# Decoder of four layers on eight cores: the attention-weighted sum over the memory in seven 64-column blocks instead of eight

### What does this kernel compute?

```python
x = x + _L1_xattn_ref(_layernorm(x, axis=-1), ctx_768, ...)   # ctx_768: (32, 1500, 96); L3 likewise

def _L1_xattn_ref(x, context, Wq, Wk, Wv, Wo, bo):            # HEADS 8, DIM_HEAD 64
    q = (x @ Wq).reshape(B, Nq, HEADS, DIM_HEAD)
    k = (context @ Wk).reshape(B, context.shape[1], HEADS, DIM_HEAD)
    v = (context @ Wv).reshape(B, context.shape[1], HEADS, DIM_HEAD)
    sim = jnp.einsum('bihd,bjhd->bhij', q, k) * SCALE
    attn = jax.nn.softmax(sim, axis=-1)
    out = jnp.einsum('bhij,bjhd->bihd', attn, v)
    return out.reshape(B, Nq, HEADS * DIM_HEAD) @ Wo + bo
```

### What was edited?

The 448 exponential columns are now taken as seven blocks of 64 side by side, in place of eight that begin every 56 columns and overlap by 8. Six blocks (three pairs `k`) are computed for every chunk. The seventh is computed once per chunk as well, but for two chunks at once after the odd one: the even chunk's in partitions 0 to 63, the odd chunk's in partitions 64 to 127. The two halves are partial sums. VectorE adds the two softmax sums (two copies across the halves, one addition and a reciprocal of its own), and TensorE adds the two halves as it turns the mix, by a matmul with `fold` (two identities of 64 under one another) in place of the fourth transpose. The score tile loses its 8 spare columns, and so the fill of them.

```diff
--- before.py
+++ after.py
@@ -1925,7 +1925,8 @@
     R = H * S
     G, RG = R // P, P
     RING, EXPS = 4, 6
-    SIDE, BLOCKS = 64, H // 2
+    SIDE = 64
+    WHOLE, BLOCKS = R // (2 * SIDE), R // (2 * SIDE) + 1
     MIX, SHIFTS, QUERIES, LAST = RING, RING + 1, RING + 2, RING + 3
     PAIRS = LC // 2
     CE = LC // EXPS
@@ -1933,22 +1934,24 @@
     HALF = H // 2
     q_high, q_low = (sb(f"{name}_{n}", [DC, 2, TB, H, S], F32R) for n in ("q_high", "q_low"))
     k_high, k_low = (sb(f"{name}_{n}", [DC, 2, LC, LP], F32R) for n in ("k_high", "k_low"))
-    sc = sb(f"{name}_sc", [LP, 2, LC, R + SIDE - S])
+    sc = sb(f"{name}_sc", [LP, 2, LC, R])
     top = sb(f"{name}_top", [LP, 2, R])
     negmax, diag = sb(f"{name}_negmax", [RG, 2, G]), sb(f"{name}_diag", [RG, 2, G, RG], F32R)
     ones_r = sb(f"{name}_ones_r", [128, 128], F32R)
     over_sum, on = sb(f"{name}_over_sum", [128, 2, BLOCKS]), sb(f"{name}_on", [128, 2, BLOCKS, DC])
+    shared, fold = sb(f"{name}_shared", [128, 2]), sb(f"{name}_fold", [128, SIDE])
     oT = sb(f"{name}_oT", [DC + 1, H, TB, S])
     TURN_AT, SHIFT_AT = 4, 8
     more = lambda n: n < g.B
     queries_of = lambda a, n: a[:, n // TB % 2, n % TB, :, :].rearrange("p h t -> p (h t)")
     half_of = lambda a, m: a[:, m // 2 % 2, :, HALF * (m % 2):HALF * (m % 2) + HALF, :]
     made_queries = lambda: g.ps[0:DC, QUERIES, 0:HALF * TB * S].rearrange("p (h b t) -> p b h t", h=HALF, b=TB)
+    side = lambda j: slice(SIDE * j, SIDE * j + SIDE)
     mixed_of = g.ps[:, MIX, :].rearrange("p (k d) -> p k d", k=BLOCKS)
     turned_mix = g.ps[0:DC, LAST, :]
     with stage(nc, name, *[f"context_{u}" for u in range(CONTEXTS)], "keys_0", "keys_1", "set", "q", "q_high", "q_low",
                "k_high", "k_low", "scores", "copied", "pair_max", "joined", "top_turned", "negmax", "diag",
-               "minus_max", "shifted", "probs", "mixed", "inverse", "normal_o", "o_turned", "o_kept", "projected",
+               "minus_max", "shifted", "probs", "mixed", "summed", "inverse", "normal_o", "o_turned", "o_kept", "projected",
                "added") as (block, s):
         context = [s[f"context_{u}"] for u in range(CONTEXTS)]
 
@@ -2025,12 +2028,18 @@
                         pe.wait_ge(s["normal_o"], n)
                 if c % CE == 0:
                     pe.wait_ge(s["probs"], EXPS * n + c // CE + 1)
-                for k in range(BLOCKS):
+                for k in range(WHOLE):
                     for j in range(2):
-                        at = (2 * k + j) * S
-                        last = nc.tensor.matmul(mixed_of[SIDE * j:SIDE * j + SIDE, k, 0:DC + 1],
-                                                sc[:, n % 2, c, at:at + SIDE], tok[:, n % CONTEXTS, c, :],
-                                                start=(c == 0 and k == 0), stop=(c == LC - 1), skip_group_check=True)
+                        at = (2 * k + j) * SIDE
+                        last = nc.tensor.matmul(mixed_of[side(j), k, 0:DC + 1], sc[:, n % 2, c, at:at + SIDE],
+                                                tok[:, n % CONTEXTS, c, :], start=(c == 0 and k == 0),
+                                                stop=(c == LC - 1), skip_group_check=True)
+                if c % 2 == 1:
+                    for j in range(2):
+                        last = nc.tensor.matmul(mixed_of[side(j), WHOLE, 0:DC + 1],
+                                                sc[:, n % 2, c - 1 + j, 2 * WHOLE * SIDE:R],
+                                                tok[:, n % CONTEXTS, c - 1 + j, :], start=False, stop=(c == LC - 1),
+                                                skip_group_check=True)
                 if c == LC - 1:
                     last.then_inc(s["mixed"], 1)
 
@@ -2040,9 +2049,10 @@
 
                     pe.wait_ge(s["o_kept"], n)
                     pe.wait_ge(s["added"], n // TB)
-                for k in range(BLOCKS):
-                    last = nc.tensor.transpose(turned_mix[:, k * 128:(k + 1) * 128], on[:, n % 2, k, :], g.ident[:])
-                last.then_inc(s["o_turned"], 1)
+                for k in range(WHOLE):
+                    nc.tensor.transpose(turned_mix[:, k * 128:(k + 1) * 128], on[:, n % 2, k, :], g.ident[:])
+                nc.tensor.matmul(turned_mix[:, WHOLE * 128:R], on[:, n % 2, WHOLE, :], fold[:], start=True, stop=True)\
+                    .then_inc(s["o_turned"], 1)
 
             def project(t):
                 pe.wait_ge(s["o_kept"], TB * t + TB)
@@ -2070,7 +2080,7 @@
                 if n > 0 and n % TB == 0:
                     project(n // TB - 1)
 
-            pe.wait_ge(s["set"], 3)
+            pe.wait_ge(s["set"], 4)
             queries(0)
             queries(1)
             for c in range(LC):
@@ -2102,7 +2112,8 @@
             link = in_order(pool, s["set"])
             link(nc.gpsimd.tensor_copy(ones_r[:], g.ones[:]))
             link(nc.gpsimd.memset(oT[DC:DC + 1, :, :, :], 1.0))
-            link(nc.gpsimd.memset(sc[:, :, :, R:], 1.0))
+            for j in range(2):
+                link(nc.gpsimd.tensor_copy(fold[side(j), :], g.ident[side(j), side(j)]))
             low_keys(0)
             low_keys(1)
             diagonal(0)
@@ -2143,7 +2154,7 @@
 
                     act.wait_ge(s["projected"], n // TB)
                 nc.scalar.copy(oT[0:DC, :, n % TB, :],
-                               turned_mix.rearrange("p (h t) -> p h t", h=H)[:, :, 0:S]).then_inc(s["o_kept"], 1)
+                               turned_mix[:, 0:R].rearrange("p (h t) -> p h t", h=H)).then_inc(s["o_kept"], 1)
 
             def late_exponentials(n, c):
                 if EARLY < EXPS and c % (LC // (EXPS - EARLY)) == 1:
@@ -2207,8 +2218,16 @@
 
             def normalize_mix(n):
                 dve.wait_ge(s["mixed"], n + 1)
-                nc.vector.reciprocal(over_sum[:, n % 2, :], mixed_of[:, :, DC]).then_inc(s["inverse"], 1)
-                dve.wait_ge(s["inverse"], n + 1)
+                for j in range(2):
+                    nc.vector.tensor_copy(shared[side(j), 0:1], mixed_of[side(1 - j), WHOLE, DC:DC + 1])\
+                        .then_inc(s["summed"], 1)
+                nc.vector.reciprocal(over_sum[:, n % 2, 0:WHOLE], mixed_of[:, 0:WHOLE, DC]).then_inc(s["inverse"], 1)
+                dve.wait_ge(s["summed"], 3 * n + 2)
+                nc.vector.tensor_tensor(shared[:, 1:2], shared[:, 0:1], mixed_of[:, WHOLE, DC:DC + 1], ALU.add)\
+                    .then_inc(s["summed"], 1)
+                dve.wait_ge(s["summed"], 3 * n + 3)
+                nc.vector.reciprocal(over_sum[:, n % 2, WHOLE:BLOCKS], shared[:, 1:2]).then_inc(s["inverse"], 1)
+                dve.wait_ge(s["inverse"], 2 * n + 2)
                 if n > 1:
 
                     dve.wait_ge(s["o_turned"], n - 1)
```

### What does the profiler show before the change?

One profiled execution on the slowest core, in us unless ns is written; L12 is line 12 of the kernel. 1 busy time (PEld: TensorE's weight loads), 2 busy tenths in 40 slices (PEclk: granted clock), 3 DMA queues, 4 the chain that ended last, 5 costly groups with the idle time before them and its releaser, 6 DMA issues. The chain is left out here.

```text
span 2109.6 us, 41841 instructions; the slowest of 8 cores (2089.2 to 2109.6 us)
## 1 busy us (share of the span) xinstructions
PE 1702.7 (81%) x16696; PEld 1398.3 (66%) x16696; DVE 1249.3 (59%) x2516; ACT 999.2 (47%) x1765; POOL 691.1 (33%) x591
## 2 busy tenths in 40 slices
PE   4989669979899697899999999999576545336696
PEld 2656447758799596788888888888455424325584
DVE  2676567633777574676776766766212299534363
ACT  2544236637688342666766766766222122112351
POOL 4390178827888332122122222221101012111210
PEclk9999779988999896899999999999768676556597
DMA  2000023202111002111221211211300210000300
GB/s 62 2 2 2 22 109 131 104 11 86 52 60 36 6 1 60 47 59 55 67 58 55 68 58 56 67 58 34 86 0 8 60 35 17 0 11 10 84 24 19
DMA packets 49178, 93.94 MB, mean 45 GB/s; under 512 B 12949, under 2 KB 31904, under 8 KB 48986
## 3 DMA queue, kind: packets, MB, share of 16 engines
q1 hardware_dynamic: 37202, 84.83, 12.8%
q10 hardware_dynamic: 11784, 6.45, 1.2%
HBM read 91.06 MB, written 0.20 MB: 43 GB/s over the span
## 5 line engine op out<-in xcount | busy, mean ns | idle before, releaser
L2138 ACT ACTIVATE x_sc<-x_sc 125x896 f32<-125x896 f32 x216 | 207.0, 958 | 246.3 <-DVE x_sc L2206 241.3
L2031 PE MATMUL ps<-x_tok,x_sc 125*64 125x97 f32 x6912 | 314.2, 249 | 0.0
L2031 PEld LDWEIGHTS ps<-x_tok,x_sc 125*64 125x64 f32 x6912 | 294.4, 137 | 17.8 <-issue 14.3
L2206 DVE TENSOR_TENSOR x_sc<-x_sc,ps 125x896 f32<-125x896 f32 x216 | 218.7, 1081 | 73.6 <-PE ps L2012 73.6
L2099 POOL TENSOR_TENSOR x_diag<-ident,x_negmax 112x448 fp32r<-112x448 f32 x36 | 33.6, 933 | 552.4 <-DVE x_negmax L2198 552.4
L2133 ACT COPY x_sc<-ps 125x448 f32<-125x448 f32 x432 | 201.8, 556 | 11.4 <-PE ps L1999 9.3
L1997 PE MATMUL ps<-x_q_high,x_k_high 96*125 96x448 f32 x432 | 171.0, 396 | 23.9 <-ACT x_sc L2133 21.4
L2189 DVE TENSOR_TENSOR x_top<-x_top,x_sc 125x896 f32<-125x896 f32 x144 | 157.3, 1092 | 20.6 <-ACT x_sc L2133 5.9
L1464 POOL TENSOR_TENSOR f_h_low<-f_h,f_h_high 128x448 fp32r<-128x448 f32 x128 | 154.0, 1227 | 37.8 <-ACT f_h_high L1500 36.1
L1999 PE MATMUL ps<-x_q_high,x_k_low 96*125 96x448 f32 x432 | 163.6, 379 | 0.0
L1998 PE MATMUL ps<-x_q_low,x_k_high 96*125 96x448 f32 x432 | 163.4, 378 | 0.0
(11 more groups left out here) (510 smaller groups left out, 3862.1 us busy)
## 6 DMA issues: line engine op xcount, KB each, us to landing
x_tok<-in_ctx SPq DMA_DIRECT2D x36, 568.4 KB
x_kT<-in_ctxT SPq DMA_DIRECT2D x36, 562.5 KB
x_raw<-in_ctx SPq DMA_DIRECT2D x32, 568.4 KB
f_gates<-gate_rows SPq DMA_DIRECT2D x8, 896.0 KB
f_w<-in_L_ffn_ew SPq DMA_DIRECT2D x12, 256.0 KB
f_raw<-in_L_ffn_WfcT SPq DMA_DIRECT2D x10, 256.0 KB
f_raw<-in_L_ffn_WprojT SPq DMA_DIRECT2D x10, 256.0 KB
x_top_tok<-in_ctx SPq DMA_DIRECT2D x4, 568.4 KB
```

The costliest lines, as they stand in the source:

```text
L2031: last = nc.tensor.matmul(mixed_of[SIDE * j:SIDE * j + SIDE, k, 0:DC + 1], sc[:, n % 2, c, at:at + SIDE], tok[:, n % CONTEXTS, c, :], star ...
L2138: nc.scalar.activation(part, part, ACT.Exp).then_inc(s["probs"], 1)
L2206: nc.vector.tensor_tensor(part, part, under(g.ps[0:LP, SHIFTS, 0:R], CE), ALU.add).then_inc(s["shifted"], 1)
```

### What were the times without the change?

| | |
|---|---|
| median of 3 runs | 2132.5 us (2110.31 to 2272.47) |
| profiled execution: time, span of its slowest core | 2111.36 us, 2109.6 us (core 2) |
| spans of the 8 cores | 2089.2 to 2109.6 us |
| PE, PEld, DVE, ACT, POOL busy | 81%, 66%, 59%, 47%, 33% of the span |

### What was predicted before the run?

The prediction took TensorE to bound the kernel where the change acts. It summed 39.3 - 3 - 2 = 34 us of gain and, from a profiled 2111 us and a median of 2132.5, expected 2080 us, range 2063 to 2108.

### Faster or slower?

Run time went down by 1.3%.

| | before | changed |
|---|---|---|
| median | 2199.93 us (4 runs, 2110.31 to 2272.47) | 2088.09 us (4 runs, 2083.39 to 2119.8) |
| profiled execution: time, span of its slowest core | 2111.36 us, 2109.6 us | 2085.44 us, 2083.7 us |
| ratio to the kernel before | | 0.9871, 95% interval 0.9824 to 0.9917 |

The change makes the kernel faster by 1.3%, about 27 us.

The account below looks back on a forecast made before the run.

Parts of the forecast that it names:

- TensorE is the bound (98 of 100 us busy at a clock of 1.00): Layer 1's cross attention: TensorE's matmuls are busy 98.03 of 100 us, VectorE 70.69 and ScalarE 64.56, so TensorE bounds it.
- The two halves of the shared pair run side by side, though they take different memory rows: Mix, seventh block: its two half-width matmuls should run at the same time, as the other pairs do.
- The mix costs 8.73 us a sequence, and loses 1.09: Mix on TensorE: 48 pairs a sequence become 42, saving 1.09 us of 8.73, at most 39.3 us in all.
- The folding matmul costs what its transpose did: Turn of the mix on TensorE: the matmul with fold costs about the same as the transpose it replaces.
- In every second step 0.2 us turns into wait for ScalarE: Fifth score chunk, steps without a projection between: about 0.2 us of saving becomes wait for ScalarE, 3 us in all.
- VectorE's longer division fits in its idle time: VectorE's softmax division: four more tiny operations, some 0.8 us, fall into the 0.90 us idle before its first maximum.
- the rival in which VectorE's delay reaches TensorE: Longer division pushes the maxima past TensorE's turn, 0.5 us a sequence; part of a 2134 us case, no separate chance given.
- the one in which the shared halves run one after another: Shared pair's halves run serially, 6 x 0.18 us a sequence, eating the gain; part of a 2134 us case, no separate chance.
- At the layers' ends the last division lies open, 1 to 2 us together: End of each layer: the last softmax division is not hidden and costs 1 to 2 us together.
- Sum 34 us, 1.6%: Whole kernel: 39.3 us removed, less 3 for waits and 2 for the layers' ends, gives 34 us or 1.6%.
- 2080 us, from a profiled 2111 us and a median of 2132.5: Whole kernel: expected time 2080 us, range 2063 to 2108, from two times of the kernel before.
- A change within 2%: Whole kernel: chance 0.82 of staying within 2%, since 2% lies above the 39.3 us that can be removed.

### Why was the prediction right in its mechanism, and which of its terms failed?

The main cause of the measured outcome, a ratio of 0.987 or 27 us less, is that one eighth of the mix's matmuls is gone from a stage that TensorE paces: 42 pairs of half-width blocks a sequence in place of 48. With the changed kernel's layout, fold and division kept, but the seventh block's pair issued at every chunk again, the steps of layer 1 went back to 19.77 and 19.97 us (19.71 and 19.92 before, 18.94 and 18.97 changed), and with five more pairs left out they fell on to 18.27 us. So it is the count of matmuls, and not the 64-column stride or the shorter score rows.

- *TensorE is the bound (98 of 100 us busy at a clock of 1.00).* Right. The gain is in the steps: 26.1 us in layer 1's 31 steps and 2.4 us in layer 3's three, of which the stretches before and behind the steps gave 0.7 back.
- *The two halves of the shared pair run side by side, though they take different memory rows.* Right: in the changed kernel's trace the instructions of a shared pair start in twos, 7 to 8 ns apart, and take 247 ns each, as those of the other pairs do; the pair at 1127.20 us is followed by the next block at 1127.37, 0.17 us later. The whole mix takes 7.47 us for 42 pairs, 0.178 us a pair, where 8.47 us were taken for 48, 0.176 a pair. The Trainium skill (TensorE: Matmul & The Clock Gate, Part 3: Packing small matmuls) says that matmuls in different tiles of the array run at the same time; the trace agrees, for tiles whose streamed operands differ as well.
- *The mix costs 8.73 us a sequence, and loses 1.09.* The share of one eighth was right, but this term failed in its size, and it is the largest miss of the sum. The 8.73 us are the line's busy time, which counts the run-out of its last matmuls beside the first ones of the next line. By the starts of the instructions the mix took 8.47 us and lost 1.00. Over 36 sequences that is 36 us, not 39.3.
- *The folding matmul costs what its transpose did.* Nearly: with the seventh pair back at every chunk, the steps were 0.06 us longer than before, 2 us in all, which the sum left out. By starts half of it lies in the turn (0.44 to 0.47 us) and half in the matmuls of the queries right behind it (0.86 to 0.89).
- *In every second step 0.2 us turns into wait for ScalarE.* Right, and its size too: 0.77 us came through in the steps without a projection, 0.94 in those with one, so 0.17 us were lost, 2.6 us in all. The cause was the one named, ScalarE's copy behind four exponentials. With three ahead of it and not four, these steps fell from 18.94 to 18.06 us and the kernel to 2065.74 us. What was missed is that GpSimd's low half of the keys, 3.39 us long and started behind the diagonal, becomes a wait of its own at the first score chunk (0.37 us). It costs nothing beside ScalarE's: with the low keys made first, the wait was gone and the usual step stayed at 18.94 us.
- *VectorE's longer division fits in its idle time.* Right within the steps: it grew by 0.62 us, the idle 0.90 us went to 0.16, and without the longer division the steps stayed at 18.93 and 18.98 us. The joined maximum still ends 1.23 us before TensorE turns it (1.64 before), so the rival in which VectorE's delay reaches TensorE did not occur, nor did the one in which the shared halves run one after another.
- *At the layers' ends the last division lies open, 1 to 2 us together.* This step failed. Two divisions lie open at the end of each layer, not one. TensorE's wait for the first went from 2.96 to 3.87 us and for the second from 0.88 to 1.49 us, on every core and in both layers, so 1.52 us a layer and 3.0 us together. With one plain reciprocal and one multiplication in place of the longer division, the waits are 3.13 and 0.88 us, so the longer division is 1.35 us of the 1.52. The rest is the shorter mix, behind which TensorE waits for the same work of VectorE. The last mix kept its saving (10.20 to 9.19 us in the mean of the cores), and the end of layer 1 became 0.6 us longer, 22.9 to 23.5 us. How long the granted clock was at half in this stretch differed too: 4.7 us before, 6.0 us in the changed kernel and 3.0 us with the plain division, in the mean of the cores, and with the plain division the end took 21.1 us. What made that difference stays open, since before and with the plain division the waits are nearly the same. The Trainium skill (TensorE: Matmul & The Clock Gate, Part 1) tells of a clock of 1.2 GHz for an engine that has been idle and 2.4 GHz for a busy one; the trace agrees, as this stretch shows both.
- *Sum 34 us, 1.6%.* Too high: the two attentions gave 27.8 us in the profile. The mix was taken 3.3 us too high, the additions on TensorE (2 us) were left out, and the ends were taken 1 us too low; together these 6.3 us are the difference.
- *2080 us, from a profiled 2111 us and a median of 2132.5.* This step failed too. The time lies between two times of before that the sum does not lead from: 34 us below 2111 is 2077 us, and 34 us below 2132.5 is 2098.5. Measured from 2132.5, 2080 us asks for 52 us or 2.5%, nearly twice the 27 us (1.3%) that came. The median before the prediction was not the kernel's usual time: beside the experiments 13 of 16 runs of the kernel before took 2107 to 2117 us. That the changed kernel's median, 2088.09 us, lies in the range of 2063 to 2108 owes something to the width of that range.
- *A change within 2%.* Right, for the reason given: the removed work is under 2% of the kernel even if all of it came through.

### What carries over to other kernels?

Cost a removed piece of TensorE work by the distance of starts in the timeline, not by its line's busy time over its count: the second counts overlapped run-out, here 3% of the mix and 8% of its saving. Then ask of each part of it which fixed-length chain of another engine spans it; what is cut inside that span comes back as wait, and a second chain just under the first shows only when the first is taken away. Look at a layer's fill and drain apart from its steps: what lies in idle time in a step lies open there, here for two divisions and not one. Before two cores' stretches are set side by side, see that both ran at the same clock: the last mix took 9.9 us before and 9.6 changed on the slowest cores, but 10.2 and 9.2 in the mean of all. Subtract a saving from one measured time and not from between two.

### What did the runs show of the hardware?

- One idle stretch of TensorE of 0.93 to 0.96 us, in a stage in which it is else 97% busy, was followed in three to five of 16 cases on each core by a granted clock of half for 3.4 us (twice 6.8), at some 1.5 us a time for the 3.4. The same idle time in two pieces of 0.37 and 0.54 us was never followed by it in these steps, nor was one stretch of 0.76 us in the kernel before or of 0.87 us with five more pairs left out. Putting two waits into one in this way made the 31 steps of layer 1 7 us longer and the kernel 0.6% slower than the changed one.
- A wait costs more than its bracket: by starts 0.71 us for a bracket of 0.54, and 0.38 us for one of 0.23. The score matmuls start every 0.20 us and are shown 0.37 us long, so each overlaps the one ahead by 0.17 us, and the one behind a wait does not.
- Two of eight cores (2 and 3, on one die) ran a dense stretch of some 100 us at a granted clock of 0.81, while cores 0 and 1 of that die were at 1.00 there (core 0 from 874 us on). In the one other trace in which 0.81 was seen, with the plain division, it came for 4 to 15 us at about 490 to 530 us, again on cores two by two (2 and 3, 4 and 5, 6 and 7).
